# Two halves for the scores and the mixing of a tile, and a new order of calls, in a local transformer stage on eight cores

## What was changed

The scores and the mixing of a tile are each issued in two halves (four pairs of heads, 64 matmuls), with other TensorE calls between the halves. The second half of the scores of a tile falls into the next round. The calls of all bodies stand in a new order, and some belong to another round than before. The load of the next piece of weights on SyncE stands behind the move of the values of the tile before rather than of the one before that, and the low parts of the first layer's weights have a semaphore of their own. No operation is added, removed or changed in size.

```diff
-LANDS = 9
+LANDS = 6
...
 # SyncE
             def body(n):
-                move_values(n - 1)
-                load_next(n + 1)
+                load_next(n - 5)
+                move_values(n - 5)
...
 # TensorE
-            def score(m):
+            def score(m, part):
...
-                for f in range(2):
-                    pe.wait_ge(q_copied[f], m + 1)
-                    pe.wait_ge(k_copied[f], m + 1)
+                pe.wait_ge(q_copied[part], m + 1)
+                pe.wait_ge(k_copied[part], m + 1)
...
-                for h in range(HP):
+                for h in range(4 * part, 4 * part + 4):
...
-                mm.then_inc(sc_ready, 1)
-                bank_read["S"] = sub_ready, m + 1
+                if part:
+                    mm.then_inc(sc_ready, 1)
+                    bank_read["S"] = sub_ready, m + 1
...
-            def mix(m):
+            def mix(m, part):
...
-                for f in range(2):
-                    pe.wait_ge(e_copied[f], m + 1)
-                for h in range(HP):
+                pe.wait_ge(e_copied[part], m + 1)
+                for h in range(4 * part, 4 * part + 4):
...
             def body(n):
                 turn_mixed(n - 2, 0)
-                score(n - 1)
-                project(n, 5)
+                hidden(pair(n - 5), 2)
                 turn_mixed(n - 2, 1)
                 spread(pair(n - 4))
+                score(n - 1, 1)
                 project(n + 1, 0)
+                project(n, 5)
+                out_project(n - 2)
+                close_mlp(pair(n - 5))
                 project(n + 1, 1)
-                hidden(pair(n - 4), 0)
-                close_mlp(pair(n - 5))
-                out_project(n - 2)
-                project(n + 1, 2)
                 turn_weights(n - 1, 0)
                 turn_weights(n - 1, 1)
+                project(n + 1, 2)
+                mix(n - 1, 0)
                 mean(pair(n - 3))
+                turn_queries(n, 0)
+                hidden(pair(n - 4), 0)
+                turn_queries(n, 1)
                 project(n + 1, 3)
-                hidden(pair(n - 4), 1)
-                turn_queries(n, 0)
-                turn_queries(n, 1)
-                mix(n - 1)
+                variance(pair(n - 3))
+                mix(n - 1, 1)
                 turn_keys(n, 0)
                 turn_keys(n, 1)
                 project(n + 1, 4)
-                variance(pair(n - 3))
-                hidden(pair(n - 4), 2)
+                hidden(pair(n - 4), 1)
+                score(n, 0)
...
 # ScalarE
             def body(n):
+                gates(pair(n - 6), 1)
+                read_values(n - 1, 4)
+                copy_keys(n - 2, 1)
+                high_weights(n)
+                copy_mixed(n - 3, 0)
+                gates(pair(n - 6), 2)
+                copy_mixed(n - 3, 1)
+                table(pair(n - 6), EXP_SET)
+                offset(pair(n - 5))
+                rough_norms(n - 1)
+                square(n, 0)
                 read_values(n - 1, 5)
-                copy_mixed(n - 3, 1)
-                offset(pair(n - 5))
-                square(n, 0)
+                exponentials(n - 2)
                 square(n, 1)
-                split_high(n + 1)
-                exponentials(n - 2)
+                copy_weights(n - 2, 0)
                 table(pair(n - 5), "gelu_and_others")
+                copy_weights(n - 2, 1)
+                square(n, 2)
+                squares(pair(n - 4))
                 gates(pair(n - 5), 0)
-                square(n, 2)
-                keep_window(n - 1)
-                copy_weights(n - 2, 0)
-                copy_weights(n - 2, 1)
-                square(n, 3)
-                squares(pair(n - 4))
                 copy_queries(n - 1, 0)
                 copy_queries(n - 1, 1)
-                gates(pair(n - 5), 1)
+                split_high(n + 1)
+                square(n, 3)
                 copy_keys(n - 1, 0)
-                copy_keys(n - 1, 1)
-                high_weights(n + 1)
-                gates(pair(n - 5), 2)
-                read_values(n, 4)
-                table(pair(n - 5), EXP_SET)
-                copy_mixed(n - 2, 0)
-                rough_norms(n)
+                keep_window(n - 1)
...
 # VectorE
             def body(n):
+                rotate(n, 2, 1)
+                gated(pair(n - 5), 0)
+                scale_mixed(n - 2)
+                rotate(n, 3, 0)
+                guard_variance(pair(n - 4))
+                gated(pair(n - 5), 1)
+                rotate(n, 3, 1)
+                sum_squares(n, 1)
+                guard(n)
+                normalise(pair(n - 4))
                 gated(pair(n - 5), 2)
-                guard_variance(pair(n - 4))
                 maximum(n - 1)
-                normalise(pair(n - 4))
                 subtract(n - 1)
                 rotate(n + 1, 0, 0)
                 rotate(n + 1, 0, 1)
+                close_attention(n - 2)
                 close_layer(pair(n - 5))
+                denominators(n - 1)
                 rotate(n + 1, 1, 0)
-                close_attention(n - 2)
                 rotate(n + 1, 1, 1)
-                gated(pair(n - 4), 0)
                 sum_squares(n + 1, 0)
                 rotate(n + 1, 2, 0)
-                denominators(n - 1)
-                rotate(n + 1, 2, 1)
-                gated(pair(n - 4), 1)
-                scale_mixed(n - 1)
-                rotate(n + 1, 3, 0)
-                rotate(n + 1, 3, 1)
-                sum_squares(n + 1, 1)
-                guard(n + 1)
```

More of the change, by code:

```diff
@@ L1124, in local_layers @@
         consts_made, consts_set = sem("consts_m"), sem("consts_s")
-        first_zero, summed = sem("first_zero"), sem("summed")
+        first_zero, first_low_ready, summed = sem("first_zero"), sem("first_low_r"), sem("summed")
         x_hi_ready, x_split, tab_made = sem("x_hi_r"), sem("x_split"), sem("tab_m")
@@ L1206, in load_next @@
                         else:
-                            sp.wait_ge(w_lo_ready, PIECES * (l + 1) + s)
+                            sp.wait_ge(w_lo_ready, PIECES * l + s)
                         W.load_piece(sp, l + 1, s)
@@ L1232, in project @@
                 if s == 0:
-                    pe.wait_ge(w_lo_ready, PIECES * l + c + 1)
+                    if l == 0:
+                        pe.wait_ge(first_low_ready, c + 1)
+                    else:
+                        pe.wait_ge(w_lo_ready, PIECES * (l - 1) + c + 1)
                 if c == 0:
@@ L1271, in turn_mixed @@
                     bank_read[f] = z_copied[f], m + 1
-            def score(m):
+            def score(m, part):
                 if not on(m):
                     return
[L1277 to L1282, removed]
-                for f in range(2):
-                    pe.wait_ge(q_copied[f], m + 1)
-                    pe.wait_ge(k_copied[f], m + 1)
+                if part == 0:
+                    if "S" in bank_read:
+                        pe.wait_ge(*bank_read["S"])
+                    if m == 0:
+                        pe.wait_ge(consts_made, 2)
+                    for c in range(2):
+                        pe.matmul(pS[:, c], ident_b[:, :], bcast_mid(mask[:, m % NT, :], HP), start=True, stop=False, skip_group_check=True)
+                pe.wait_ge(q_copied[part], m + 1)
+                pe.wait_ge(k_copied[part], m + 1)
                 if m % 2 == 0 and m % NT:
                     pe.wait_ge(prev_copied, m // 2 - m // NT)
-                for h in range(HP):
+                for h in range(4 * part, 4 * part + 4):
                     for w in range(NW):
@@ L1294, in score @@
                                            k_t[rows, h, k0:k0 + 2 * WIN], start=False, stop=True, skip_group_check=True)
-                mm.then_inc(sc_ready, 1)
-                bank_read["S"] = sub_ready, m + 1
-            def mix(m):
+                if part:
+                    mm.then_inc(sc_ready, 1)
+                    bank_read["S"] = sub_ready, m + 1
+            def mix(m, part):
                 if not on(m):
                     return
-                if "S" in bank_read:
-                    pe.wait_ge(*bank_read["S"])
-                pe.wait_ge(v_moved, MOVES * (m + 1))
-                for f in range(2):
-                    pe.wait_ge(e_copied[f], m + 1)
-                for h in range(HP):
+                if part == 0:
+                    if "S" in bank_read:
+                        pe.wait_ge(*bank_read["S"])
+                    pe.wait_ge(v_moved, MOVES * (m + 1))
+                pe.wait_ge(e_copied[part], m + 1)
+                for h in range(4 * part, 4 * part + 4):
                     for w in range(NW):
@@ L1311, in mix @@
                                            v_t[m % 2][rows, w, h], start=True, stop=True)
-                mm.then_inc(pv_ready, 1)
-                bank_read["S"] = zn_ready, m + 1
+                if part:
+                    mm.then_inc(pv_ready, 1)
```

(11 more changed lines are left out.)

## The program it belongs to

```python
for i in range(6):                       # x: [B, 1024, 128]
    x = attn_layer(shift_tokens(x), ...) + x
    x = ffn_layer(shift_tokens(x), ...) + x

def attn_layer(x, Wqkv, qs, ksc, Wo):
    q, k, v = split(x @ Wqkv)            # 16 heads of 64
    q, k = rotary(l2norm(q) * qs), rotary(l2norm(k) * ksc)
    # windows of 32 queries look at their own and the previous 32 keys
    sim = einsum('bhwie,bhwje->bhwij', q, look(k)) * 8 + mask
    out = einsum('bhwij,bhwje->bhwie', softmax(sim), look(v))
    return out @ Wo

def ffn_layer(x, ...):
    a, gate = split(layernorm(x) @ W1 + b1)
    return a * gelu(gate) @ W2 + b2
```

## Where the time went without the edit

| what | value |
|---|---|
| time, median of 2 runs | 1396.31 us (1395.8 to 1396.81) |
| the profiled execution | 1398.34 us, span 1396.5 us on the slowest core |
| spans of the eight cores | 1371.2 to 1396.5 us |
| TensorE matmul busy | 1226.9 us (88%) |
| VectorE busy | 996.7 us (71%) |
| ScalarE busy | 821.0 us (59%) |
| GpSimd busy | 690.4 us (49%) |

### Profiler output for the unedited kernel

The page is one execution under the profiler, slowest core; times in us unless marked ns, Lnnn a source line. Parts: engine busy times, 40 slices in busy tenths (PEclk is TensorE's granted clock), DMA queues, the critical chain, the costliest instruction groups (busy, mean ns, idle before and its releaser), DMA issues. The chain is left out here.

```text
span 1396.5 us, 44399 instructions; the slowest of 8 cores (1371.2 to 1396.5 us)
## 1 busy us (share of the span) xinstructions
PE 1226.9 (88%) x18357; PEld 872.7 (62%) x18357; DVE 996.7 (71%) x1456; ACT 821.0 (59%) x1608; POOL 690.4 (49%) x767
## 2 busy tenths in 40 slices
PE   6999999867899999999999999999999986899743
PEld 4533433224777877788787877878778874455422
DVE  2867777127888888888888888889888842655236
ACT  3366766534666776667676766767666652154412
POOL 2323450008776777677767766777666623200012
PEclk8589999658999999999999999999999995599855
DMA  2000000033342223232332332333222210000000
GB/s 61 1 1 0 1 0 1 0 115 92 80 101 70 78 78 101 71 78 78 101 85 78 98 76 75 91 103 81 63 63 63 63 33 23 1 1 1 1 0 8
DMA packets 44760, 73.96 MB, mean 53 GB/s; under 512 B 10624, under 2 KB 12544, under 8 KB 44432
## 3 DMA queue, kind: packets, MB, share of 16 engines
q1 hardware_dynamic: 43936, 70.33, 19.1%
q0 software_dynamic: 192, 0.59, 0.2%
q10 hardware_dynamic: 432, 0.20, 0.1%
HBM read 20.49 MB, written 0.26 MB: 15 GB/s over the span
## 5 line engine op out<-in xcount | busy, mean ns | idle before, releaser
L306 ACT ACTIVATE att_PT<-att_pS 128x512 f32<-128x512 f32 (+3 forms) x384 | 187.1, 542 | 162.4 <-PE att_pS L254 86.9
L339 DVE TENSOR_REDUCE att_neg_wide<-att_pM 128x1 f32<-128x1024 f32 (+3 forms) x192 | 203.5, 1087 | 75.9 <-PE att_pM L195 38.6
L1598 POOL TENSOR_TENSOR lw_cos_p<-lw_cos_p,lt_rn 128x1024 f32<-128x1024 f32 x96 | 182.7, 1904 | 6.9
L1411 ACT ACTIVATE lt_sq<-lt_pP 128x512 f32<-128x512 f32 x192 | 112.1, 595 | 68.6 <-PE lt_pP L1239 65.1
L1237 PE MATMUL lt_pP<-lw_w_hi,lt_x_hi 128*128 128x512 f32 x288 | 139.2, 483 | 13.1 <-POOL lt_x_lo L1613 7.2
L1574 POOL TENSOR_TENSOR lw_cos_p<-lw_cos_p,lw_sin_p 128x512 f32<-128x512 f32 x96 | 122.7, 1278 | 41.0 <-DVE lw_sin_p L1682 41.0
L1682 DVE TENSOR_TENSOR lw_cos_p<-lt_pP,lt_tab 128x512 f32<-128x512 f32 x192 | 131.5, 685 | 13.1 <-ACT lt_sq L1411 12.0
L1682 DVE TENSOR_TENSOR lw_sin_p<-lt_pP,lt_tab 128x512 f32<-128x512 f32 x192 | 128.9, 671 | 1.4
L1575 POOL TENSOR_TENSOR lw_cos_p<-lw_cos_p,lw_sin_p 128x512 f32<-128x512 f32 x96 | 122.6, 1277 | 0.0
L192 PE MATMUL att_pM<-att_KS,att_QZ 128*128 128x512 f32 (+1 forms) x296 | 107.4, 457 | 12.2 <-DVE att_QZ L357 7.2
L1238 PE MATMUL lt_pP<-lw_w_lo,lt_x_hi 128*128 128x512 f32 x288 | 115.2, 400 | 2.5 <-issue 2.5
(11 more groups left out here) (306 smaller groups left out, 2626.0 us busy)
## 6 DMA issues: line engine op xcount, KB each, us to landing
lw_v_t<-lw_v_sb SPq DMA_DIRECT2D x288, 128.0 KB
lw_v_t<-lw_v_sb SPq DMA_DIRECT2D x192, 64.0 KB
lw_stage<-l_wqkv SPq DMA_DIRECT2D x30, 256.0 KB, 2.8
lw_w_o<-l_wo SPq DMA_DIRECT2D x6, 512.0 KB, 4.5
lw_w<-l_w SPq DMA_DIRECT2D x6, 341.0 KB, 4.4
lw_w<-l_w SPq DMA_DIRECT2D x6, 192.0 KB, 7.1
lw_cos_p<-l_wqkv SPq DMA_DIRECT2D x4, 256.0 KB, 5.1
lw_rotary<-c_rotary SPq DMA_DIRECT2D x1, 1024.0 KB, 10.2
```

Source lines behind the costliest of these rows:

```text
L306: act.activation(A.PT[:, GRP * (i % 2) + h, c0:CH], A.pS[s % 3][:, c0:CH], ACT.Exp).then_inc(A.exps, 1)
L339: dve.tensor_reduce(heads[:, n % 2, qt, j, STACK:STACK + 1], A.pM[at % 2][:, :, :].rearrange("p k n -> p (k n)")[:, 0:width], AX.X, ALU.ma ...
L1598: pool.tensor_tensor(cp, cp, bcast_last(rn[:, side], LD), ALU.mult).then_inc(scaled[side], 1)
```

## A guess before measuring

The prediction took TensorE to bound the local transformer. From 1396 us it took off 45 us of idle time and added 10 us (7 us new waits, 3 us remaining stalls), giving 1361 us, range 1346 to 1390 us.

## On the chip

New time over old: 0.9852, so faster.

The changed kernel took 1373.25 us in the median of 11 runs, where the kernel before took 1396.31 us in 10. The ratio is 0.9852, with a 95% interval of 0.9827 to 0.9878: 1.5% faster.

A forecast was written before the change was run, and what follows sets the result against it.

The forecast's parts named there:

- What bounds the stage: Local transformer: TensorE bounds it, busy in 376.7 of 400 us, and no semaphore from another engine holds it.
- The stalls come from the supply of instructions: TensorE's bursts of 128 small matmuls and 128 weight loads: instruction supply likely causes the idle time, 0.93 us per tile.
- The gain of 45 us: TensorE in the local stage: 0.93 us idle per tile, about 45 us to win over 48 tiles by spreading the bursts.
- 3 us of stalls that stay: TensorE in the local stage: about 3 us of the stalls at issue stay after the bursts are spread.
- New semaphore waits of 7 us: TensorE in the local stage: smaller slack brings new waits for other engines, 0.15 us per tile, 7 us.
- The price of the split, put at nothing: Halved scores and mixing on TensorE: no operation removed, half a burst takes about 0.74 us, no term for further borders.
- faster by over 2% at 0.60: Whole kernel: chance 0.60 of faster by over 2%, against 0.32 within 2% and 0.08 slower by over 2%.

## Review

### Why the prediction was right in its mechanism and half right in its sum

The main cause of the measured outcome has two parts of opposite sign. Breaking up the bursts of small matmuls (128 in a row for a tile's scores, and 128 for its mixing), with enough other calls between the halves, removed stalls of TensorE of 0.92 us per tile, 44 us over 48 tiles. The further borders between small and full matmuls, which the split makes, added 0.49 us of work per tile, 24 us. The difference is the gain: the local stage went from 800.8 to 780.1 us, that is 20.7 of the 23.1 us by which the kernel went from 1396.31 to 1373.25 us (ratio 0.9852). These parts come from idle time, which understates a delay; counted by the starts of the matmuls, the delays fell by 1.10 us per tile and the work rose by 0.57 us, with the same sign and nearly the same ratio. The split without the new order gained nothing in time (0.9996), and the new order with the blocks whole lost 6%: the gain needs both.

- **What bounds the stage: right.** The prediction said that TensorE bounds it and waits for no other engine. Before, all its waits are at issue, 34.5 us in 600 us of the stage; after, it is busy in 397.9 of 400 us.
- **The stalls come from the supply of instructions: right.** Before, 248 of the 251 gaps of more than 0.55 us from 450 to 1050 us stand at the end of a page of 256 instructions, in a dense burst or shortly behind it, and at each the first instruction of the next page started 1.17 to 1.64 us after the last transfer of instructions had ended. At the other 518 page ends the median was 3.08 us. With the blocks joined again in the new order the waits at issue came back to 33.5 us in 600 us, so the order by itself isn't what cured them. With the split alone, in the old order, they fell to 8.5 us; with the new order too, to 1.4 us. The prediction called this the likely cause and had no row that tied a stall to a page.
- **The gain of 45 us, with 3 us of stalls that stay: right.** 0.96 us per tile before and 0.04 after make 46 us and 2 us.
- **New semaphore waits of 7 us: wrong.** There are none to speak of: 0 to 0.4 us in 600 us on the eight cores. A mixing half starts 0.33 us behind the projection before it, which could be a wait for the copy of the exponentials, but scores behind a projection, in the kernel with the split alone, start 0.33 us behind it too.
- **The price of the split, put at nothing: the step that failed.** The prediction said that the change removes no operation and took a half as exactly half of the whole, 0.74 us, so its sum has no term for the further borders. But the same matmuls took longer. A half holds TensorE for 0.79 us, the whole for 1.41 us, and each entry costs about 0.1 us more. The split alone, in the old order, raised the work from 15.72 to 16.21 us per tile, the same as in the changed kernel, cut the stalls from 0.96 to 0.23 us at issue, and left the time at 0.9996 of the one before (0.9974 to 1.0017). Cutting the mixing into four raised the work by a further 0.23 us per tile, and the ratio from 0.9852 to 0.9965 (0.9948 to 0.9983). The new order with the blocks whole again left the work of TensorE, counted by starts, at 15.69 us per tile against 15.65 before.
- **The sum.** 1396 - 45 + 10 gave 1361 us; with 24 us for the borders in place of 7 us for waits it would have been 1378 us, by 5 us from the 1373 us measured. The range of 1346 to 1390 us held it. What I held likeliest, faster by over 2% at 0.60, didn't come: the gain was 1.5%, which I had given 0.32. That 1361 us lies within 12 us of the measured time owes something to luck: the 7 us for waits that didn't come stood in for part of the 24 us that the borders cost.

The Trainium skill, "TensorEngine Tiling (Array Packing)", section "Tiling Modes", says that a change of the tiling mode drains TensorE. The trace agrees: the next full matmul starts 146 ns behind the last one of 64 rows and 32 columns, against about 10 ns between two of those. A full matmul behind another group of full ones pays nothing like it: the projection starts 31 ns behind the last of the 16 matmuls of the output. That the 146 ns are a drain and nothing else, no run here shows.

What stays open is why the new order with the blocks whole again takes 1.06 times the time of the kernel before. Its trace names 36 us of waits for ScalarE and VectorE in 600 us, and by the starts its delays are 2.82 us per tile against 1.30 before, with the work unchanged. So the time is lost in waits, but which call they start from wasn't tried. Nor did a run change the distance between the halves alone, or the time that a page needs.

### What to carry to other kernels

When TensorE waits for nothing but issue, number its instructions and look at whether the gaps repeat at one place in a page of 256. If they do, put slower calls inside the dense bursts: with 1.5 to 2.6 us of them between halves of 64 hardly any stall stayed here, nor with 0.6 to 1.5 us between quarters of 32; with 0.6 to 0.9 us between halves, in the old order of calls, a quarter of the stalls stayed. Price each further switch between small and full matmuls, here about 0.23 us going in and out (0.12 to 0.32 us net for each further block, less for shorter ones), before cutting finer than the stalls demand: with two parts the kernel gained 1.5%, with four for the mixing only 0.35%. And the pieces that are moved may be what covers another engine's copy, so a reordered body is not to be edited one call at a time without looking at the waits.

### What the runs showed of the hardware that was not expected

- The stalls at issue stand at instruction numbers with one remainder by 256 (187 or 188; 248 of 251 gaps of more than 0.55 us on eight cores), and the longest was 3.07 us idle. The transfers of the instruction queue took about 1.1 us each (median, 450 to 1050 us), and a stalled page's first instruction started 1.17 to 1.64 us after the end of the last one. Of the 3445 page ends read in the five traces, 8 lie less than 1.17 us after such an end.
- The first 32 small matmuls of a block start 8 ns apart in the mean; from then on it is 9 to 14 ns.
- Leaving a block of matmuls with 64 rows and 32 columns costs 146 ns up to the next full matmul's start, entering one about 0.1 us, with 32, 64 and 128 matmuls in the block alike.
